# Last stage of a graph kernel: seven of eight reciprocals looked up and one gathered, one-hots split four and four, block numbers loaded in another place

### What does this kernel compute?

```python
exp_e = jnp.exp(e)                                    # one score per edge
denom = jax.ops.segment_sum(exp_e, src, num_segments=N)
att = exp_e / denom[src]                              # one reciprocal looked up per edge
out = jax.ops.segment_sum(hi * att, dst, num_segments=N)
x = _layernorm(x + out, axis=-1)
```

### What was edited?

One more tile of a half is looked up and one fewer gathered. The one-hots are divided four to ScalarE and four to GpSimd. The loads of the eight windows move from behind the look-up's one-hots to behind the second (2 windows), fourth (2) and seventh (4) selection. The indices of the gathers are put in place by a DMA of SyncE instead of a copy of VectorE.

```diff
-LOOKED = (0, 1, 2, 3, 4, 5)
-FETCHED = (6, 7)
-HOT_POOL = (1, 4, 7)
-HOT_ACT = (0, 2, 3, 5, 6)
+LOOKED = (0, 1, 2, 3, 4, 5, 6)
+FETCHED = (7,)
+HOT_POOL = (1, 3, 5, 7)
+HOT_ACT = (0, 2, 4, 6)
+LOADED_AFTER = {1: 2, 3: 2, 6: 4}
...
+            def stage_fetch(h, group):
+
+                sp.dma_start(idx_now[:, h * FETCHES:(h + 1) * FETCHES],
+                             src_t[:, ds(group * HALF + LOOKS, FETCHES)]).then_inc(idx_in[h], 16)
...
             with sp.Fori(0, TURNS - 1) as i:
                 for q in range(QUADS):
+                    if q % 2 == 0:
+                        for k in range(FETCHES):
+                            sp.wait_ge(rden_in[q // 2 * FETCHES + k], 16 * (i + 1))
+                        stand_alone(sp)
+                        stage_fetch(q // 2, 2 * i + q // 2 + 2)
                     sp.wait_ge(rows_used, USED + LAYER_B * T + i * TPI + (q + 1) * QUAD)
...
-                pool.wait_ge(idx_ready, group + 1)
+                pool.wait_ge(idx_in[h], 16 * (lap + 1))
...
-            def hot_lo(s, group, lap, added_next=None):
+            def hot_lo(s, group, lap):
...
                     dve.tensor_scalar(lo_hot[:, s, e0:e1], lo_row[:, s, e0:e1], node_c[:, 0:1], None,
                                       ALU.is_equal).then_inc(lo_hot_ready, 1)
-                    if added_next is not None:
-                        windows += load_windows(added_next * HALF + q * QUAD, DVE_E, QUAD)
...
-            def weights_of(s, group, lap, more):
+            def weights_of(s, group, lap, added_next=None):
...
                 for j in LOOKED:
...
                                                    ALU.is_equal, ALU.mult, accum_out=rden_e[:, s * HALF + j:s * HALF + j + 1])
+                    if added_next is not None and LOADED_AFTER.get(j):
+                        windows += load_windows(added_next * HALF + len(windows), DVE_E, LOADED_AFTER[j])
...
-                if more:
-                    first = (group + 2) * HALF + LOOKS
-                    dve.tensor_copy(idx_now[:, s * FETCHES:(s + 1) * FETCHES], src_t[:, ds(first, FETCHES)]).then_inc(idx_ready, 1)
+                return windows
...
                 for h in range(2):
-                    weights_of(1 - h, 2 * i + h + 1, i + h, True)
-                    windows = hot_lo(1 - h, 2 * i + h + 3, i + 1 + h, 2 * i + h)
+                    windows = weights_of(1 - h, 2 * i + h + 1, i + h, 2 * i + h)
+                    hot_lo(1 - h, 2 * i + h + 3, i + 1 + h)
                     add_half(i, h, windows)
```

More of the change, by code:

```diff
@@ L364, in gnn @@
         rden_out = sem("rden_out")
-        idx_ready = sem("idx_ready")
+        idx_in = sems("idx_in", 2)
         rden_in = sems("rden_in", 2 * FETCHES)
@@ L573, in _ @@
                 load_quad(q, 0)
+            def stage_fetch(h, group):
+                sp.dma_start(idx_now[:, h * FETCHES:(h + 1) * FETCHES],
+                             src_t[:, ds(group * HALF + LOOKS, FETCHES)]).then_inc(idx_in[h], 16)
+            for h in range(2):
+                stage_fetch(h, h)
             sp.wait_ge(rden_taken, 1)
@@ L689, in weigh_half, with fetch_half @@
                                        ALU.is_equal, ALU.mult).then_inc(hot_pool, 1)
-            def fetch_half(group, h):
-                pool.wait_ge(idx_ready, group + 1)
+            def fetch_half(lap, h):
+                pool.wait_ge(idx_in[h], 16 * (lap + 1))
                 stand_alone(pool)
@@ L701, in _ @@
             for h in range(2):
-                fetch_half(h, h)
+                fetch_half(0, h)
             with pool.Fori(0, TURNS - 1) as i:
@@ L705, in _ @@
                     weigh_half(i, h)
-                    fetch_half(2 * i + h + 2, h)
+                    fetch_half(i + 1, h)
             for h in range(2):
@@ L1467, in _ @@
             dve.tensor_copy(hi_t, hi_t.bitcast(i32)).then_inc(hi_ready, 1)
-            for h in range(2):
-                dve.tensor_copy(idx_now[:, h * FETCHES:(h + 1) * FETCHES],
-                                src_t[:, h * HALF + LOOKS:(h + 1) * HALF]).then_inc(idx_ready, 1)
             dve.wait_ge(den_added, 8 + T + TPI + 1)
@@ L1490, in _ @@
             dve.wait_ge(exp_kept, TURNS + 1)
-            def hot_lo(s, group, lap, added_next=None):
+            def hot_lo(s, group, lap):
                 dve.wait_ge(lo_in[s], 16 * (lap + 1))
-                windows = []
                 for q in range(LO_HOTS):
@@ L1499, in hot_lo @@
                                       ALU.is_equal).then_inc(lo_hot_ready, 1)
-                    if added_next is not None:
-                        windows += load_windows(added_next * HALF + q * QUAD, DVE_E, QUAD)
-                return windows
-            def weights_of(s, group, lap, more):
+            def weights_of(s, group, lap, added_next=None):
                 here = slice(s * HALF, (s + 1) * HALF)
@@ L1510, in weights_of @@
                 dve.wait_ge(looked_up, group + 1)
+                windows = []
                 for j in LOOKED:
@@ L1534, in _ @@
             hot_lo(1, 1, 0)
-            weights_of(0, 0, 0, True)
+            weights_of(0, 0, 0)
             hot_lo(0, 2, 1)
@@ L1539, in _ @@
                 for h in range(2):
-                    weights_of(1 - h, 2 * i + h + 1, i + h, True)
-                    windows = hot_lo(1 - h, 2 * i + h + 3, i + 1 + h, 2 * i + h)
+                    windows = weights_of(1 - h, 2 * i + h + 1, i + h, 2 * i + h)
+                    hot_lo(1 - h, 2 * i + h + 3, i + 1 + h)
                     add_half(i, h, windows)
                 own.leave(TURNS - 2)
-            weights_of(1, GROUPS - 3, TURNS - 2, True)
-            windows = hot_lo(1, GROUPS - 1, TURNS - 1, GROUPS - 4)
+            windows = weights_of(1, GROUPS - 3, TURNS - 2, GROUPS - 4)
+            hot_lo(1, GROUPS - 1, TURNS - 1)
             add_half(TURNS - 2, 0, windows)
[L1547 to L1551, removed]
+            add_half(TURNS - 2, 1, weights_of(0, GROUPS - 2, TURNS - 1, GROUPS - 3))
+            add_half(TURNS - 1, 0, weights_of(1, GROUPS - 1, TURNS - 1, GROUPS - 2))
+            add_half(TURNS - 1, 1, load_windows((GROUPS - 1) * HALF, DVE_E))
             dve.wait_ge(bank_free, HALF + T)
```

### Where does the old version spend its time?

The page is one execution under the profiler, slowest core; times in us unless marked ns, Lnnn a source line. Parts: engine busy times, 40 slices in busy tenths (PEclk is TensorE's granted clock), DMA queues, the critical chain, the costliest instruction groups (busy, mean ns, idle before and its releaser), DMA issues.

```text
span 9990.0 us, 135511 instructions
## 1 busy us (share of the span) xinstructions
PE 6503.8 (65%) x28366; PEld 4854.2 (49%) x28367; DVE 4968.9 (50%) x15679; ACT 1516.5 (15%) x4582; POOL 7314.1 (73%) x7786
## 2 busy tenths in 40 slices
PE   4666666666666666666666666677777777766665
PEld 3344434444434434443444344466666666666664
DVE  3333333333333333343333333377777777788888
ACT  0000000010000000000000000022222222266667
POOL 6777777757777777757777777667777777777775
PEclk6555555565555555555555555588888888888887
DMA  3222222222222222222222222256666666644444
GB/s 86 53 53 53 53 53 53 53 65 53 53 53 53 53 53 53 53 71 53 53 53 53 53 53 53 60 172 181 182 182 181 182 182 182 167 122 123 123 123 120
DMA packets 948880, 915.97 MB, mean 92 GB/s; under 512 B 268320, under 2 KB 785291, under 8 KB 948806
## 3 DMA queue, kind: packets, MB, share of 16 engines
q0 software_dynamic: 253760, 548.48, 21.2%
q1 hardware_dynamic: 629652, 264.39, 9.4%
q10 hardware_dynamic: 65426, 102.64, 4.0%
HBM read 769.30 MB, written 143.80 MB: 91 GB/s over the span
## 4 chain that ended last, share of the span: by engine, by line
POOL 46%; issue 23%; DMA 14%; PE 6%; DVE 6%; ACT 2%; DVEq 2%; POOLq 0%; ACTq 0%; SPq 0%
POOL rows L638 46%; DMA rows<-table_g,idx_now 8%; DMA rows<-in_x,idx_now 4%; PE psum L971 4%; DVE agg L1274 2%; DVE big L1513 2%; ACT hot L864 2%; PE psum L1102 1%; DMA rows<-table_p,idx_now 1%; DVEq L400 1%; DMA x_of<-rows 1%; PE psum L984 0%; DMA table_g<-work 0%; ACT big L856 0%; DVE big L1521 0%
## 5 line engine op out<-in xcount | busy, mean ns | idle before, releaser
L971 PE MATMUL psum<-rows,hot 128*128 128x128 f32 x9984 | 3902.7, 495 | 2358.9 <-DMA rows<-table_g,idx_now 1578.1
L971 PEld LDWEIGHTS psum<-rows,hot 128*128 128x128 f32 x9984 | 2499.6, 311 | 3761.9 <-issue 1719.3
L638 POOL DMA_INDIRECT rows<-table_g,idx_now x3328 | 3147.4, 946 | 1134.4 <-issue 932.6
L1286 DVE TENSOR_TENSOR agg<-agg,psum 128x128 f32 x4992 | 1431.8, 287 | 4072.7 <-PE psum L971 3943.3
L638 POOL DMA_INDIRECT rows<-table_p,idx_now x1664 | 1604.4, 964 | 517.5 <-issue 511.1
L638 POOL DMA_INDIRECT rows<-in_x,idx_now x1664 | 1575.4, 947 | 507.3 <-issue 412.2
L1072 PE MATMUL psum<-rows,ident 128*128 128x129 f32 x3328 | 804.6, 328 | 482.1 <-DMA rows<-table_p,idx_now 476.0
L1102 PE MATMUL psum<-rows,hot 128*128 128x128 f32 x3328 | 630.1, 346 | 393.3 <-ACT hot L864 387.2
L1072 PEld LDWEIGHTS psum<-rows,ident 128*128 128x128 f32 x3328 | 591.2, 222 | 594.5 <-issue 380.5
L1257 DVE TENSOR_TENSOR hot<-psum,rel_both 128x512 f32<-128x512 f32 x1248 | 852.3, 683 | 0.2
L1069 PE MATMUL psum<-big,work 128*128 x3328 | 762.7, 315 | 82.6 <-ACT work L829 79.1
(11 more groups left out here) (159 smaller groups left out, 4170.6 us busy)
## 6 DMA issues: line engine op xcount, KB each, us to landing
x_of<-rows SPq DMA_DIRECT2D x416, 256.0 KB, 3.1
rows<-x_of SPq DMA_DIRECT2D x416, 256.0 KB, 2.9
rows<-table_g,idx_now POOLq DMA_INDIRECT x3328, 2.5
work<-rel_rows ACTq DMA_DIRECT2D x208, 256.0 KB, 3.9
big<-lo_rows ACTq DMA_DIRECT2D x208, 192.0 KB, 3.0
rows<-in_x,idx_now POOLq DMA_INDIRECT x1664, 2.5
rows<-table_p,idx_now POOLq DMA_INDIRECT x1664, 3.2
idx_now<-src_t SPq DMA_DIRECT2D x832, 4.0 KB
```

The source lines that it names most:

```text
L638: pool.indirect_dma_start(out=slots[:, slot, 0:wide], out_offset=None, in_=table, in_offset=bass.IndirectOffsetOnAxis(ap=idx_now[:, at:at ...
L971: ins = pe.matmul(ps[q][:, (t % QUAD) * D:(t % QUAD + 1) * D], hot[:, t % HALF, :], row_of(t, D), start=True, stop=True)
L1286: dve.tensor_tensor(to, to, ps[q][:, (j % QUAD) * D:(j % QUAD + 1) * D], ALU.add).then_inc(added[j], 1)
```

### How fast was the old version?

| what | value |
|---|---|
| median of 3 runs | 9989.93 us |
| profiled execution: time, span | 9991.69 us, 9990.0 us |
| stretch 9000:9900 of the last stage (900 us): busy PE, DVE, ACT, POOL | 607.12, 745.97, 587.31, 674.08 us |
| granted TensorE clock there | 0.86 |
| idle of ACT before its first operation of a half, sum over 153 | 291.9 us |
| idle of POOL before its one-hots, waiting for the weights, sum over 141 | 141.9 us |
| idle of DVE before the copy that opens `weights_of` (76 of 153, once a turn), of 0.33 us each | 24.8 us |
| starts of successive selections (L1513) in one half | 9407.43, 9407.67, 9407.91, 9408.14, 9408.38, 9408.62 |
| last selection starts, weights multiplied (L1521) from | 9408.62, 9408.98 |

### What was predicted before the run?

VectorE's own work was taken to bound the last stage: 0.72 us removed a half, 0.24 and 0.03 added, 0.34 of loads exposed, so about 0.10 us less, 20 us over 208 halves; 9970 us, range 9915 to 10,035.

### Did it help?

New time over old: 1.0117, so slower.

The changed kernel takes 10,109.73 us (median of six runs, 10,101.87 to 10,111.98) against 9,990.77 us of the kernel before in the same comparison (9,989.91 to 9,993.94). The ratio is 1.0117, with a 95% interval of 1.0104 to 1.013: slower by 119 us. The forecast was 9970 us with a range of 9915 to 10,035 us.

The account below looks back on a forecast made before the run.

Parts of the forecast that it names:

- VectorE bounds the stage: Last stage, 9000:9900: VectorE's own order of work sets the pace, 153 halves of 5.88 us each, waiting for no engine.
- the loop's end: Last stage: the only VectorE wait granted, 0.33 us once a turn, was said to look like this.
- The new split of the one-hots and the gather less: ScalarE and GpSimd: four and four one-hots and one gather fewer move nothing by themselves, as both engines wait for the weights.
- SyncE's staging: Gather indices placed by SyncE's DMA: should stay off the path, an index being wanted a whole half after it is asked for.
- What goes and what the seventh selection costs: VectorE, each half: 0.72 us removed; a seventh selection adds 0.24 us and a one-hot 384 wide 0.03 us.
- the gaps and the index copy: VectorE, each half: idle 0.16 us between look-up one-hots, 0.43 us before the sums and the copy's 0.13 us go.
- What the loads cost in all: VectorE's sequencer, each half: four windows take 0.34 us, eight 0.68 us.
- its strongest way to the slower side: Sequencer has no lead over the selections: all 0.68 us exposed, a half 0.23 us longer, kernel 10,037 us.
- How much of them is hidden: Window loads behind VectorE's selections: half of the 0.68 us, 0.34 us, was estimated to stay exposed.
- the forecast's own sum: VectorE, each half: 0.45 us shorter without the loads, about 0.10 us less with 0.34 us of loads exposed.

### Why was the prediction wrong?

**The main cause of the measured loss.** The forecast was 9,970 us, 20 us faster than before; the kernel took 10,109.73 us, 119 us more than before. The change split VectorE's two loads of four window numbers a half into loads of two, two and four and put them among its selections. A load of two takes 0.53 us of the sequencer where a load of four took 0.34, and VectorE stands still for most of it: 0.51 and 0.47 us for each of the two short loads, in the two halves of a turn. With the rest of the change kept and only the loads put back, the kernel took 9,986.44 us, beside 9,975.78 us of the kernel before. With the loads alone moved in the kernel before, it took 10,105.58 us. With the change kept and the two short loads joined to one of four behind the fourth selection, it took 9,924.19 us. So the short loads, by their length and by standing where nothing hides them, turn a gain of 52 us (0.9947 of the time before) into a loss of 119 us (1.0117).

**VectorE bounds the stage: right.** It waited for no other engine before, apart from 24.8 us in 76 turns that the profile puts down to ScalarE and the forecast took for the loop's end; with the loads put back the same wait, 0.30 us once a turn, shows no engine that ends it. After the change ScalarE and GpSimd waited for its weights for 459.3 and 279.7 us of 900, longer than before (291.9 and 141.9). The new split of the one-hots and the gather less were not run by themselves; together with the seventh selection, its matmuls and SyncE's staging they cost 10.7 us, 0.05 us a half, which leaves little for them, as forecast.

**What goes and what the seventh selection costs: right in kind, small errors in size.** The forecast took 0.72 us a half off for the gaps and the index copy, and put 0.03 on for a wider one-hot, 0.69 us net; the stretch from the weights to the sums fell by 0.89 and 0.82 us in the two halves. The copy was worth about 0.16 us and not 0.13: with the loads put back and the copy gone, the first one-hot starts 0.12 us after the multiplication, where it was 0.28. The forecast took the gaps at their idle time, 0.16 + 0.43 us, but from the first one-hot to the first sum it is now 0.49 us where it was 1.23 us, 0.74 less: instructions without a gap also overlap, as the selections do, which last 0.31 us and start 0.24 us apart. The seventh selection cost the 0.24 us of the forecast.

**What the loads cost in all: the step that failed.** The forecast took the eight windows at 0.68 us a half, from 0.34 us for four, as if two windows took half of that. The loads of two took 0.53 us each, and the sum of the loads was 0.53 + 0.53 + 0.34 = 1.40 us, twice the term. Even its strongest way to the slower side, a sequencer with no lead and nothing hidden, stopped at 0.68 us and 10,037 us, as it priced the loads the same way.

**How much of them is hidden: also missed.** The forecast let half be hidden, 0.34 us. Of the 1.40 us only 0.21 was: 1.19 us were exposed. Hiding needs a lead of the sequencer over the engine, and the load behind the second selection has none: it begins at 9403.8, after the selection at 9403.69. With four selections ahead of it the load of four began about 0.1 us before the fourth had begun and cost 0.16 us out of 0.34. That is the half-hidden load that the forecast had assumed for all. With the measured 1.19 us in place of 0.34 the forecast's own sum, 0.45 us less for a half without its loads, gives -0.45 + 1.19 = 0.74 us a half; the larger saving ahead of the sums (0.86 in place of 0.69) brings it to 0.57 us, the measured one.

The Trainium skill, "Advanced Engine Details and Errata", section "Sequencer Loop", says that other engine instructions can be read and queued while the sequencer's own code runs. For what is queued ahead of a register load the trace agrees: with two loads of four among the selections, the fourth selection started at 9402.41, while the load behind it, begun at 9402.3, was running. For what stands behind the load it doesn't: in the kernel before, the second look-up one-hot, which has no register in its address and no wait of its own, started at 9409.77, and the load ahead of it ran from 9409.4 for 0.34 us (window 9409.2:9409.7). The measurement decides here: a load holds back what stands behind it.

```profile
L400 DVEq TENSOR_LOAD <-tile_win x1: 340/340/340, 9409.4 to 9409.4; - x1
```

**SyncE's staging: off the path, but not with the room that was claimed.** The forecast said that an index is wanted a whole half after it is asked for. In the kernel with the loads put back, GpSimd waited for that transfer 18 times in 144 halves, 34.6 us in all and up to 2.3 us, and VectorE, which waited for GpSimd once, for 0.3 us, was not held by it: the kernel was still within 11 us of before; in the changed kernel itself no such wait shows among those of 9000:9900.

### What carries over to other kernels?

Price a register load by its own record in the sequencer's rows, in the exact count and starting word that the change will use, and never by scaling another one's: here splitting a load of four made it 0.2 us longer for half the words. Keep the loads in whole, aligned fours, and put them behind enough instructions for the sequencer to have run ahead; here two selections gave it no lead, four gave it about 0.1 us, and the load behind the four was still half exposed. When an engine that sets the pace shows idle time that nothing ends, look at the sequencer's records in that gap before anything else.

### What did the runs show of the hardware?

The length of a VectorE register load from SBUF falls into two lines. Loads of 4, 8 and 16 words that begin at a multiple of four took 0.34, 0.60 and 1.10 us (the 8 behind the loop of the last stage, the 16 in the stages of the three layers, all in the kernel before), about 0.064 us for a further word. The others took 0.52 to 0.54 us for two words, at offsets of 0, 2 and 6 from a multiple of eight, 0.97 us for four words from an offset of two, and 1.41 us for six from an offset of two, 0.22 us for a further word. The same count of four thus cost 0.34 or 0.97 us by where the words begin. The rows of the 8 and of the 16 are these, from the windows 9930:9990 and 1000:1100 of the kernel before:

```profile
L400 DVEq TENSOR_LOAD <-tile_win x3: 595/598/602, 9930.9 to 9939.1; - x3
```

```profile
L400 DVEq TENSOR_LOAD <-tile_win x5: 1098/1101/1102, 1013.5 to 1093.5; - x5
```

Why there are two lines no run shows. A count of six from an aligned word wasn't tried, nor one of three or five, nor loads of eight or sixteen from an offset of two. The Trainium skill, "DMA: Bandwidth & Descriptors", section "Latency and other measured facts", gives a floor of about 600 ns for a `tensor_load`. The traces don't show this floor: an aligned load of four took 0.34 us, and a load of two 0.53 us.
